# Edge loop of a graph layer: VectorE makes the spread indicator of the pair two ahead before the message of this pair

## The chip, the cores and the metric

One core of a Trainium2 chip runs the whole layer as one program. The metric is the device time of one execution in microseconds; runs are compared by their medians. TensorE (PE), VectorE (DVE), ScalarE (ACT), GpSimd (POOL) and the queue that issues plain transfers (SP) each work through their own list of instructions in order, and they wait for one another on semaphores.

## The reference, cut to what matters

The layer has a message-passing part over 100,000 edges, a global attention part, and a slice-attention part behind both. The change touches the message-passing part alone:

```
filt = silu(edge_attr_20 @ Wf1 + bf1) @ Wf2 + bf2      # per edge, 256 wide
msg  = xn[dst] * filt                                  # rows of the normed nodes, gathered by dst
agg  = segment_sum(msg, src, num_segments=6250)        # added up by src
h    = silu(agg @ Wu1 + bu1) @ Wu2 + bu2
```

## The kernel before, in words

**Tiling.** The edges are sorted by `dst`. They are cut into tiles of 128, two tiles are a pair, four pairs are a chunk (`PAIRS = 4`), and there are 98 chunks, so 392 pairs. The edge loop works pair by pair. The steps of the global attention part are dealt out over the same loop: `along` calls `work(j)` at the end of every pair, and at some of the 56 places of a group this is an extra matmul, activation or vector step (`output`).

**One pair, engine by engine.** Sorted edges need rows of a window of 128 nodes only, so the gather is a matmul. DVE makes a 0/1 matrix `spread` (L1146, `indicate`) by comparing the `dst` ids with the row numbers of the window. PE multiplies it with the window's rows (L954, `gather`), ACT copies the result out (L1083, `gathered`). PE makes the filter of the pair (L964, L966, `filt`), DVE multiplies filter and gathered rows (L1182, `message`). ACT rounds the message to a high half (L1076), DVE makes the low half (L1151, `low_half`). DVE also makes the matrix `same` (L1161, `equal`), which says which edges of a tile have the same `src`; PE multiplies it with both halves (L978, `merge`), so that equal rows of a tile are added up; ACT copies these sums out (L1065); DVE works out which table row each goes to (L1171 and L1174, `out_rows`); and POOL issues one indirect transfer for each tile, which adds 128 rows to a table in memory (L911, `scatter`).

**Tables.** There are four tables, `t % 4` picks one, and a scatter waits until the scatter before it on the same table has landed. All four are in use throughout, before and after the change. `summed`, the buffer that ACT copies into and the scatters read, holds two chunks: `copy_sums` waits until the scatters of the same places two chunks earlier have landed.

**Order on each engine.** All orders are written out by hand. In the turn of pair n, PE does: the gather of pair n+1, the filter of n, one product of the edge attributes' hidden layer (L944, `hidden`), the merge of n-1, then an extra step if this place has one. ACT does: the copy of the gathered rows n+1, the rounding of attributes, the silu (L1057), the high half of n, the copy of the sums of n-1. DVE does: message n, spread n+2, equal of the chunk after, low half n, the low half of attributes in two turns out of four (L1137, `low_attr`), the rows of n-1, then an extra step. The filter's banks, the messages and the `spread` matrices each have two buffers, which alternate from pair to pair. The gather has one bank.

**Waits that the change moves.** `indicate` of pair n+2 waits for the gather of pair n (it reuses its buffer), and for every second pair for the `dst` ids that SP loads (L808). `message` waits for the filter and the gathered rows of its pair and for the merge of pair n-2.

Of the kernel before, what the change touches and what calls it, by code (L numbers as in the profile page):

```python
# [684 lines left out]
def is_first(v):  # L685
    return isinstance(v, int) and v == 0
# [21 lines left out]
def messages_and_attention(nc, sem, sb, g):  # L708
# [87 lines left out]
    with nc.Block() as block:  # L796
# [334 lines left out]
        def _(dve):  # L1131
            V = nc.vector

            def low_attr(c, h):

                dve.wait_ge(attr_rounded, 2 * c + h + 1)
                V.tensor_tensor(attr_parts[64:SPAN, h, :], attr[64:SPAN, h, :],  # L1137
                                attr_parts[64:SPAN, h, :].bitcast(F32), ALU.subtract).then_inc(attr_ready, 1)

            def indicate(c, j):  # L1140

                if j % 2 == 0:
                    dve.wait_ge(drow_in[j // 2], 16 * (c + 1))
                if not (is_first(c) and j < 2):
                    dve.wait_ge(gath_made, PAIRS * c + j - 1)
                V.tensor_scalar(spread[:, j % 2, :], dst_row[:, j // 2, ds(j % 2 * PC, PC)],  # L1146
                                g.window_row[:, ds(PAIRS * c + j, 1)], None, ALU.is_equal).then_inc(spread_ready, 1)

            def low_half(c, j):
                dve.wait_ge(high_ready, PAIRS * c + j + 1)  # L1150
                V.tensor_tensor(msg_low[:, j % 2, :, 0:C], msg[:, j % 2, :, :], msg_high[:, j % 2, :, 0:C].bitcast(F32),  # L1151
                                ALU.subtract).then_inc(low_ready, 1)

            def equal(i, p, j):

                c = 2 * i + p
                if j == 0:
                    dve.wait_ge(row_in[p], 16 * i + 16)
                if not is_first(i):
                    dve.wait_ge(sum_made, PAIRS * (c - 2) + j + 1)  # L1160
                V.tensor_tensor(same[:, p, 2 * j:2 * j + 2, :], src_row[:, p, ds(j * PC, PC)].rearrange("p (t n) -> p t n", n=P),  # L1161
                                g.src_f[:, ds(c * ET + 2 * j, 2)].unsqueeze(2).to_broadcast([P, 2, P]),
                                ALU.is_equal).then_inc(same_ready, 1)

            def out_rows(c, p, j):

                dve.wait_ge(sum_ready, PAIRS * c + j + 1)
                here = ds(c * ET + 2 * j, 2)  # L1170
                V.scalar_tensor_tensor(out=redirect[:, j % 2, :], in0=summed[p][:, ds(2 * j, 2), C], scalar=g.first_limit[:, 0:1],  # L1171
                                       in1=g.to_trash[:, here], op0=ALU.is_gt, op1=ALU.mult).then_inc(redirected, 1)
                dve.wait_ge(redirected, PAIRS * c + j + 1)
                V.tensor_tensor(out_idx[:, here], redirect[:, j % 2, :], g.src_f[:, here], ALU.add).then_inc(out_ready, 1)  # L1174

            def message(c, j):
                dve.wait_ge(gath_copied, PAIRS * c + j + 1)
                dve.wait_ge(late_in[j], 32 * (c + 1))
                dve.wait_ge(filt_made, PAIRS * c + j + 1)
                if not (is_first(c) and j < 2):  # L1180
                    dve.wait_ge(sum_made, PAIRS * c + j - 1)
                V.tensor_tensor(msg[:, j % 2, :, :], fps[j % 2][:].rearrange("p (t c) -> p t c", c=C),  # L1182
                                gathered[:, j, :, :], ALU.mult).then_inc(msg_ready, 1)

            def chunk(i, p, last, work):
                c = 2 * i + p
                for j in range(PAIRS):
                    message(c, j)
                    if j < 2:
                        indicate(c, j + 2)  # L1190
                    elif not last:
                        indicate(c + 1, j - 2)
                    if not last:
                        equal(i + p, 1 - p, j)
                    low_half(c, j)
                    if not last and j % 2 == 0:
                        low_attr(c + 1, j // 2)
                    if j:
                        out_rows(c, p, j - 1)
                    elif not is_first(c):  # L1200
                        out_rows(c - 1, 1 - p, PAIRS - 1)
                    work(j)
# [47 lines left out]
            for j in range(PAIRS):  # L1250
                equal(0, 0, j)
            along(dve, chunk, output)
            out_rows(NCH - 1, 1, PAIRS - 1)

# [935 lines left out]
```

## Time and profile before

| what | us |
|---|---|
| median of 3 runs (2301.31 to 2310.48) | 2307.29 |
| the profiled execution's own time | 2302.29 |
| its span, first to last instruction | 2300.5 |
| edge loop, from the first message to the start of the last | 206.2 to 1772.7 |
| scatters, from the first to the start of the last | 212.5 to 1783.2 |

The span is one execution under the profiler; 1.8 us of its own time lie outside it. Behind the scatters come the node update and the slice attention, which the change leaves as they are. The shares of busy time over the span (PE 84%, DVE 69%, POOL 64%, ACT 59%) mix the edge loop with the stages around it, in which POOL has little to do.

### The profile page before, as it was taken

To read this page: it belongs to the slowest core of one execution; us is meant where nothing else is said; L and a number is where in the kernel's file an instruction comes from. 1 tells how busy PE (TensorE), PEld (TensorE's weight loads), DVE (VectorE), ACT (ScalarE), POOL (GpSimd) and SP (SyncE) were. 2 spreads that over 40 slices of the span, in tenths; PEclk is the share of its full clock that TensorE was granted. 3 is DMA by queue.
4 is the path that set the end of the run, shared out by engine and by line. 5 is a ranking of instruction groups with operands and counts; after the bars stand their busy time and mean duration, and the time that the engine had idled before them with its cause. 6 is when DMAs were issued, how large, how long until landed. Compare 5 with 4: busy or idle time off the path is not lost. (4 is left out here: it accounts for less than half of the span.)

```text
span 2300.5 us, 41215 instructions
## 1 busy us (share of the span) xinstructions
PE 1925.9 (84%) x10226; PEld 1592.2 (69%) x10226; DVE 1593.9 (69%) x3624; ACT 1353.8 (59%) x2428; POOL 1464.5 (64%) x991
## 2 busy tenths in 40 slices
PE   4686899889888988898889888988897486899878
PEld 3465677767766776677677767776776365688668
DVE  6555777777767776777677767777775467899745
ACT  2333766676667666666666666667665364566423
POOL 2122887788788877887788778878887460355400
PEclk9898999999999999999999999999999796899979
DMA  8656888988898889888888898889887881000002
GB/s 293 276 227 175 155 148 147 180 155 150 143 179 149 152 144 176 157 146 147 172 155 149 144 171 159 149 142 181 152 149 123 244 285 55 1 0 0 20 19 94
DMA packets 306121, 337.28 MB, mean 147 GB/s; under 512 B 35430, under 2 KB 269399, under 8 KB 305808
## 3 DMA queue, kind: packets, MB, share of 16 engines
q0 software_dynamic: 112896, 102.81, 37.8%
q1 hardware_dynamic: 187088, 227.31, 32.2%
q10 hardware_dynamic: 5888, 4.40, 0.8%
q8 instruction: 88, 1.44, 0.3%
q14 instruction: 161, 1.32, 0.2%
HBM read 179.32 MB, written 155.07 MB: 145 GB/s over the span
## 5 line engine op out<-in xcount | busy, mean ns | idle before, releaser
L911 POOL DMA_INDIRECT sums<-summed,out_idx x784 | 1261.3, 1609 | 334.3 <-issue 178.8
L966 PE MATMUL bank<-wf,hidT 128*128 128x256 f32 x3136 | 791.1, 380 | 0.0
L966 PEld LDWEIGHTS bank<-wf,hidT 128*128 128x128 f32 x3136 | 541.0, 190 | 52.6
L1057 ACT ACTIVATE hidT<-bank,bf 128x512 f32<-128x512 f32 x392 | 269.4, 687 | 447.8 <-PE bank L944 446.3
L1182 DVE TENSOR_TENSOR msg<-bank,gathered 128x512 f32<-128x512 f32 x392 | 271.1, 692 | 353.7 <-PE bank L966 340.9
L954 PE MATMUL bank<-window,spread 128*128 128x256 f32 x784 | 205.5, 344 | 198.4 <-DVE spread L1146 186.2
L954 PEld LDWEIGHTS bank<-window,spread 128*128 128x128 f32 x784 | 121.9, 189 | 297.0 <-DVE spread L1146 187.5
L1151 DVE TENSOR_TENSOR msg_low<-msg,msg_high 128x512 fp32r<-128x512 f32 x392 | 271.5, 693 | 48.4 <-ACT msg_high L1076 22.5
L964 PE MATMUL bank<-gnn_bf_halves,ones 128*128 128x256 f32 x784 | 295.8, 377 | 0.0
L1083 ACT ACTIVATE gathered<-bank 128x512 f32<-128x512 f32 x392 | 232.6, 593 | 51.9 <-PE bank L954 49.3
L1076 ACT ACTIVATE msg_high<-msg 128x512 fp32r<-128x512 f32 x392 | 246.9, 630 | 20.2 <-DVE msg L1182 19.7
L944 PE MATMUL bank<-attr_parts,wf_parts 84*128 84x512 f32 x392 | 231.0, 589 | 10.6 <-DVE attr_parts L1137 8.2
L1065 ACT ACTIVATE summed<-pair 128x516 f32<-128x516 f32 x392 | 229.3, 585 | 1.1 <-PE pair L978 1.1
L978 PE MATMUL pair<-msg_high,same 128*128 128x258 f32 x784 | 207.7, 286 | 2.0 <-DVE msg_low L1151 1.9
L978 PE MATMUL pair<-msg_low,same 128*128 128x258 f32 x784 | 203.4, 280 | 0.0
L1161 DVE TENSOR_TENSOR same<-src_row,src_f 128x256 fp32r<-128x256 int16 x392 | 162.0, 414 | 0.0
L978 PEld LDWEIGHTS pair<-msg_low,same 128*128 128x128 f32 x784 | 150.2, 192 | 16.9
L1146 DVE TENSOR_SCALAR spread<-dst_row,window_row 128x256 fp32r<-128x256 int16 x392 | 161.0, 411 | 0.0
L978 PEld LDWEIGHTS pair<-msg_high,same 128*128 128x128 f32 x784 | 150.0, 191 | 15.3 <-DVE msg_low L1151 5.5
L964 PEld LDWEIGHTS bank<-gnn_bf_halves,ones 128*128 128x128 f32 x784 | 149.1, 190 | 10.2
L1137 DVE TENSOR_TENSOR attr_parts<-attr,attr_parts 20x512 fp32r<-20x512 f32 x196 | 133.9, 683 | 11.6 <-ACT attr_parts L1072 5.5
L1072 ACT ACTIVATE attr_parts<-attr 84x512 fp32r<-84x512 f32 x196 | 122.1, 623 | 16.6 <-DMA attr<-attr_T 16.6
(327 smaller groups left out, 2847.5 us busy)
## 6 DMA issues: line engine op xcount, KB each, us to landing
window<-xn_halves SPq DMA_DIRECT2D x392, 128.0 KB, 3.6
sums<-gate SPq DMA_DIRECT2D x32, 800.0 KB, 10.0
src_row<-id_rows SPq DMA_DIRECT2D x98, 256.0 KB, 4.5
dst_row<-id_rows SPq DMA_DIRECT2D x196, 128.0 KB
part<-sums SPq DMA_DIRECT2D x48, 512.0 KB, 6.0
attr<-attr_T SPq DMA_DIRECT2D x588, 40.0 KB
xn_halves<-xn_halves SPq DMA_DIRECT2D x7, 1792.0 KB, 6.5
sums<-summed,out_idx POOLq DMA_INDIRECT x784
```

The costliest lines, as they stand in the source:

```text
L911: nc.gpsimd.indirect_dma_start(g.sums_dram[k], bass.IndirectOffsetOnAxis(ap=out_idx[:, ET * c + t:ET * c + t + 1], axis=0), summed[c % 2][ ...
L944: T.matmul(hps[:], g.wf1_parts[:, ds(f * P, P)], attr_parts[:, h, :], start=True, stop=True).then_inc(hid_made, 1)
L954: mm = T.matmul(gps[:, ds(t * C, C)], spread[:, j % 2, ds(t * P, P)], window[:, j, :], start=True, stop=True)
L964: T.matmul(out, g.ones2[:], g.bf2[:], start=True, stop=False)
L966: mm = T.matmul(out, hidT[:, j // 2, f, ds((2 * (j % 2) + t) * P, P)], g.wf2[:, f, :], start=False, stop=f == CB - 1)
L978: mm = T.matmul(sps[:, t, 0:XW], same[:, p, 2 * j + t, :], half[:, j % 2, t, :], start=k == 0, stop=k == 1)
L1057: A.activation(hidT[:, h, f, :], hps[:], ACT.Silu, bias=g.bf1[:, f:f + 1]).then_inc(hid_ready, 1)
L1065: A.activation(summed[p][:, ds(2 * j, 2), :], sps[:, :, 0:XW], ACT.Copy).then_inc(sum_ready, 1)
L1076: A.activation(msg_high[:, j % 2, :, 0:C], msg[:, j % 2, :, :], ACT.Copy).then_inc(high_ready, 1)
L1083: A.activation(gathered[:, j, :, :], gps[:].rearrange("p (t c) -> p t c", c=C), ACT.Copy).then_inc(gath_copied, 1)
L1151: V.tensor_tensor(msg_low[:, j % 2, :, 0:C], msg[:, j % 2, :, :], msg_high[:, j % 2, :, 0:C].bitcast(F32), ALU.subtract).then_inc(low_read ...
L1182: V.tensor_tensor(msg[:, j % 2, :, :], fps[j % 2][:].rearrange("p (t c) -> p t c", c=C), gathered[:, j, :, :], ALU.mult).then_inc(msg_read ...
```

## The change

In DVE's turn of a pair, `indicate` is called ahead of `message` and no longer behind it. Nothing else is edited: the same instructions run on every engine, with the same waits, and the orders of the other engines stay.

```
             def chunk(i, p, last, work):
                 c = 2 * i + p
                 for j in range(PAIRS):
-                    message(c, j)
                     if j < 2:
                         indicate(c, j + 2)
                     elif not last:
                         indicate(c + 1, j - 2)
+                    message(c, j)
                     if not last:
                         equal(i + p, 1 - p, j)
                     low_half(c, j)
```

## Rows read from the trace of the kernel before

**Rows 1.** Page, costliest groups: busy us, mean ns, idle before, its releaser.

```profile
L911 POOL DMA_INDIRECT sums<-summed,out_idx x784 | 1261.3, 1609 | 334.3 <-issue 178.8
L1182 DVE TENSOR_TENSOR msg<-bank,gathered 128x512 f32<-128x512 f32 x392 | 271.1, 692 | 353.7 <-PE bank L966 340.9
L954 PE MATMUL bank<-window,spread 128*128 128x256 f32 x784 | 205.5, 344 | 198.4 <-DVE spread L1146 186.2
L1151 DVE TENSOR_TENSOR msg_low<-msg,msg_high 128x512 fp32r<-128x512 f32 x392 | 271.5, 693 | 48.4 <-ACT msg_high L1076 22.5
L1146 DVE TENSOR_SCALAR spread<-dst_row,window_row 128x256 fp32r<-128x256 int16 x392 | 161.0, 411 | 0.0
```

**Rows 2.** Timeline of a pair: start us, us, engine, line, idle before and releaser.

```profile
999.68 0.74 PE L954 MATMUL bank<-window,spread 128*128 128x256 f32 x2
...
1001.35 1.03 PE L966 MATMUL bank<-wf,hidT 128*128 128x256 f32 x4
1001.46 0.16 DVE L1174 TENSOR_TENSOR out_idx<-redirect,src_f 128x2 f32 x1
...
1002.03 0.59 PE L944 MATMUL bank<-attr_parts,wf_parts 84*128 84x512 f32 x1
...
1002.59 0.69 DVE L1182 TENSOR_TENSOR msg<-bank,gathered 128x512 f32<-128x512 f32 x1 [0.97 <-PE bank L966]
...
1002.81 0.28 PE L978 MATMUL pair<-msg_low,same 128*128 128x258 f32 x1
1003.19 0.34 DVE L1146 TENSOR_SCALAR spread<-dst_row,window_row 128x256 fp32r<-128x256 int16 x1
1003.31 0.63 ACT L1076 ACTIVATE msg_high<-msg 128x512 fp32r<-128x512 f32 x1
...
1003.45 0.42 DVE L1161 TENSOR_TENSOR same<-src_row,src_f 128x256 fp32r<-128x256 int16 x1
...
1003.76 0.50 PE L954 MATMUL bank<-window,spread 128*128 128x256 f32 x2 [0.67 <-DVE spread L1146]
...
1003.97 0.69 DVE L1151 TENSOR_TENSOR msg_low<-msg,msg_high 128x512 fp32r<-128x512 f32 x1
```

**Rows 3.** The lines of message and spread: ns min/median/max, first and last start.

```profile
L1182 DVE TENSOR_TENSOR msg<-bank,gathered x392: 677/692/693, 206.2 to 1772.7; 128x512 f32<-128x512 f32 x196
...
L1146 DVE TENSOR_SCALAR spread<-dst_row,window_row x392: 342/346/689, 196.4 to 1766.9; 128x256 fp32r<-128x256 int16 x196
```

**Rows 4.** Line of the scatters, the same columns.

```profile
L911 POOL DMA_INDIRECT sums<-summed,out_idx x784: 1538/1540/2061, 212.5 to 1783.2; - x196
```

**Rows 5.** Waits of the whole span: us in total, times, longest us.

```profile
POOL sums L911 <- issue: 178.8, 585, 0.6
...
POOL sums L911 <- DVE out_idx L1174: 111.9, 90, 23.4
...
POOL sums L911 <- ACT summed L1065: 23.4, 75, 0.9
...
POOL sums L911 <- DMA sums<-summed,out_idx: 20.1, 34, 2.8
```

**Rows 6.** POOL's timeline, single scatters.

```profile
980.23 1.92 POOL L911 DMA_INDIRECT sums<-summed,out_idx  x1 [0.30 <-issue]
...
991.78 2.06 POOL L911 DMA_INDIRECT sums<-summed,out_idx  x1 [0.30 <-issue]
994.15 1.54 POOL L911 DMA_INDIRECT sums<-summed,out_idx  x1 [0.30 <-issue]
```

**Rows 7.** Busy time by stretch, scatters alone: stretch, length, POOL busy (count), clock, DMA share.

```profile
928.00:1009.00 81.00, 68.08 (x42) 1.00 0.89 155
```

**Rows 8.** Busy time by stretch, all engines: PE, PEld, DVE, ACT, POOL, clock, DMA share.

```profile
206.00:1776.00 1570.00, 1370.01 (x7117) 1142.85 (x7115) 1117.32 (x2657) 1051.63 (x1826) 1253.77 (x780) 1.00 0.86 155
```

**Rows 9.** DVE's timeline, a message with little idle time before it.

```profile
990.32 0.69 DVE L1182 TENSOR_TENSOR msg<-bank,gathered 128x512 f32<-128x512 f32 x1 [0.39 <-PE bank L966]
```

**Rows 10.** Page, DMA issues: count, size, median us to landing.

```profile
src_row<-id_rows SPq DMA_DIRECT2D x98, 256.0 KB, 4.5
```

More of the change, by code:

```diff
@@ L1187, in chunk @@
                 for j in range(PAIRS):
-                    message(c, j)
                     if j < 2:
@@ L1192, in chunk @@
                         indicate(c + 1, j - 2)
+                    message(c, j)
                     if not last:
```

## The prediction

> **What bounds the kernel now.** I read the page's costliest groups first, because the change is in one loop and those rows give each of its instructions with the wait in front of it. In the loop two waits face each other [rows 1]. DVE idles 353.7 us ahead of its 392 messages, nearly all of it for PE's filter. PE idles 198.4 us ahead of its gathers, 186.2 us of it for DVE's spread. Each waits for the other once in a pair.
>
> The timeline of one pair shows why [rows 2]. The filter ends at 1002.38 and the message starts at 1002.59. Only behind it does DVE make the spread, from 1003.19 to 1003.53. PE has meanwhile finished the hidden product and the merge, at 1003.09, and stands idle 0.67 us until the gather can start at 1003.76. DVE had nothing to do from 1001.62, the end of the row numbers, to 1002.59. The spread that PE waits for needs nothing that the message makes: its buffer was free once the gather two pairs earlier was done, which had run at 999.68 for 0.74 us.
>
> So the loop's period is a ring: filter, message, spread, gather, filter. From the first and the last message it is (1772.7 - 206.2) / 391 = 4.006 us for a pair [rows 3]. PE ran at full clock, 1.00 in this stretch, which is the 2.4 GHz level [rows 8].
>
> Then I read the engine that the ring does not name. POOL's line and the waits in front of it [rows 4, 5] show that it has almost no room: a scatter takes 1.609 us in the mean [rows 1], and between two of them there are 178.8 / 585 = 0.306 us of issue, in which it waits for nothing. Two scatters for a pair are 2 x (1.609 + 0.306) = 3.83 us, of a period of 4.006. This is the number that decides.
>
> **The change part by part.** No instruction is added or removed, and no transfer is new. One instruction of DVE with its two waits goes ahead of another.
>
> PE's wait for the spread goes. The spread of pair n+2 is then made at the end of DVE's turn for n-1, in the idle time ahead of message n; in the pair shown it would run from about 1001.7 to 1002.1 and stand ready 1.0 us before PE ends its merge. PE alone would need 4.006 - 186.2/392 = 4.006 - 0.475 = 3.53 us for a pair.
>
> DVE: its work for a pair is 4.006 - 353.7/392 = 4.006 - 0.902 = 3.10 us, spread included. But the two instructions behind the message, spread and equal, covered the 0.66 us that ACT needs for the high half; with equal alone there the low half is no earlier than before, for it started at 1003.97 and the high half ended at 1003.94 [rows 2]. So from message to low half nothing shrinks, and the spread's mean of 0.411 us [rows 1] adds in front: 3.10 + 0.41 = 3.51 us. The cover is the idle time ahead of the message. It is 0.90 us in the mean and shorter than the spread in some pairs, 0.39 us in one [rows 9]; there the message comes a little late, which the two buffers of filter and message let PE absorb. If there were no cover at all, the message would be 0.41 us late in each pair, 161 us over the loop, and that is the first rival's term.
>
> The two waits of the spread now stand in front of message, equal, low half and rows, and so in front of PE's merge and POOL's scatter. The wait for the gather of pair n is over about 2 us earlier (1000.42 against 1002.59 at the message) [rows 2]. The wait for the `dst` ids: SP issues a half chunk of them about two pairs ahead of its use, 8 us at 4.0 us for a pair, and the like load of `src` ids lands in 4.5 us [rows 10]; the spread moves ahead by the message and its wait, some 1.5 us, so 2 us of cover are left. I cost both waits at nothing; the upper end, a late load in each of 98 chunks by 1 us, is 98 us. SP's own waits for the spread end earlier, not later, and POOL's queue is not passed.
>
> POOL: with PE at 3.53 and DVE at 3.51 us, its 3.83 us become the longest. Sums are kept for two chunks, so PE and ACT can run up to some eight pairs ahead; then ACT's copy of the sums waits for a landed scatter, and the loop goes at POOL's rate. What POOL now loses is idle time beyond the issue gap. From its first start to its last end are 1783.2 + 1.5 - 212.5 = 1572.3 us [rows 4]. The busy part is 1261.3 us; the idle part is 334.3 - 23.4 = 310.9 us, without the wait ahead of the first [rows 1, 5]; of that 783 x 0.306 = 239.6 us are issue. So only 71 us can go, though PE loses 186 us of waiting.
>
> How long is a scatter when none waits? Bounds: all at the median of 1.540 us, 783 x 1.846 = 1445 us; all pairs like 1.54 and 1.92 us, both seen [rows 6], a mean of 1.73 and 783 x 2.036 = 1594 us. I take the stretch from 928 to 1009, in which POOL already runs scatter upon scatter: 68.08 / 42 = 1.621 us [rows 7], so 783 x 1.927 = 1509 us. I add what the waits for an earlier landing hold beyond issue, 20.1 - 34 x 0.306 = 9.7 us [rows 5], since four tables stay four. The sum is 1519 us in place of 1572.3, a gain of 53 us.
>
> **A rule weighed.** The spread takes 346 ns in the median but up to 689, and its mean is 411 [rows 1, 3]; a scatter takes 1.540 us in the median but up to 2.061 [rows 4]. They seem to hold each other up by parts of an instruction. The Trainium skill's page "SBUF — State Buffer", section "Who interferes with whom", says that a VectorE instruction in a two-port mode, `tensor_scalar` among those that can be, and GpSimd share a port pair, and that whoever comes second is blocked for the whole of the other's instruction. By that rule a spread that meets a running scatter would wait for its end, and this change would put that wait ahead of the message; the row's largest excess, 0.34 us, is far below a scatter's 1.54, so the trace doesn't bear out the whole length. By the row the spread stays at 0.41 us and is hidden; by the rule the result is the fourth rival's.
>
> **The rivals.**
> - The message is the bound: DVE's new order makes it late by the spread each time, and PE waits for that. For it: idle times as short as 0.39 us [rows 9]. Against: 0.90 us in the mean. PE gains 0.475 and loses 0.411 in a pair, 0.064 x 392 = 25 us: 2277 us.
> - Scatters shrink to 1.54 us, because DVE's work falls on other moments. Then 1445 + 10 = 1455 us, a gain of 117 us: 2185 us. For it: the median. Against: the stretch at 1.621.
> - Slower: scatters stretch. Loop and POOL run in step, so each pair could meet DVE's low half at the same bad moment: 1.54 and 1.92 us for ever. 1594 + 10 = 1604 us, a loss of 32 us: 2334 us. It decides from a mean of (1572.3 - 9.7) / 783 - 0.306 = 1.69 us on. Against: landings vary, which moves the phase about.
> - Slower, by a blocked spread: a scatter runs 1.6 of 1.9 us, so a spread would wait 0.84 x 0.8 = 0.67 us in the mean. DVE then needs 3.10 + 0.35 + 0.67 = 4.12 us for a pair, 0.11 x 392 = 45 us lost: 2347 us. Against: the maximum of 689 ns.
> - No change: another wait, a late window or `dst` load, takes the spread's place at the gather: 2302 us. The DMA engines are 0.86 busy in the loop [rows 8] and would be about 0.86 x 1572 / 1519 = 0.89; a scatter's landing is rarely waited for [rows 5].
>
> **How the numbers follow.** The sum is against the profiled execution's own time, 2302.3 us, which is 5 us under the median of the runs: 2302.3 - 53 = 2249 us. I give the forecast 0.60, with 2231 (71 us gained) to 2270 as its own range; the message as bound 0.15; short scatters 0.10; stretched scatters 0.06; the blocked spread 0.03; no change 0.06. What a measurement of this kernel can tell from no change is 0.5%, about 11.5 us. Faster by more: 0.60 + 0.15 + 0.10 less some 0.04 at their upper edge, 0.81. Within: 0.06 + 0.04 and a little of the stretched case, 0.11. Slower: 0.08. The range from 2190 to 2293 holds the forecast, the late message, and a part of the short scatters, and leaves out both slow cases and no change.
>
> **What the profile after would show.** Right, step by step: PE's idle time ahead of the gather falls from 198.4 to under 40 us; the spread starts ahead of the message by the timeline; DVE's idle time moves off the message to the rows or stays partly there; POOL's waits for row numbers (111.9 us) nearly vanish but for the first 23.4; "issue" is the releaser of almost all 784 scatters; ACT's copy of the sums begins to wait for landed scatters; the last scatter starts near 1730 us. Wrong: a scatter's mean above 1.69 us; a message that idles little while POOL still waits for row numbers; waits of the spread for `dst` ids; or an idle gather that names another releaser.

## The result, and the profile after

The changed kernel takes 2241.17 us (median, 2240.39 to 2243.45) against 2306.32 us before (four runs, the three above among them): a ratio of 0.972, 95% interval 0.9699 to 0.9741, so 65 us or 2.8% faster. The prediction was 2249 us, 2190 to 2293. The profiled execution took 2241.27 us, with a span of 2239.3.

The page's costliest groups of the changed kernel, columns as in [rows 1]:

```profile
L911 POOL DMA_INDIRECT sums<-summed,out_idx x784 | 1257.0, 1603 | 269.7 <-issue 200.2
...
L1151 DVE TENSOR_TENSOR msg_low<-msg,msg_high 128x512 fp32r<-128x512 f32 x392 | 273.0, 696 | 170.6 <-ACT msg_high L1076 124.0
L1182 DVE TENSOR_TENSOR msg<-bank,gathered 128x512 f32<-128x512 f32 x392 | 267.5, 682 | 83.4 <-PE bank L966 56.2
...
L954 PE MATMUL bank<-window,spread 128*128 128x256 f32 x784 | 193.9, 329 | 72.8 <-issue 35.1
...
L1146 DVE TENSOR_SCALAR spread<-dst_row,window_row 128x256 fp32r<-128x256 int16 x392 | 158.6, 405 | 47.9 <-issue 34.4
```

Against [rows 1], DVE's idle time ahead of the messages has fallen from 353.7 to 83.4 us, and PE's ahead of the gathers from 198.4 to 72.8. DVE has a new idle time ahead of the low half, 170.6 us for 48.4, of which 124.0 us end with ACT's high half: the spread no longer covers ACT's rounding. POOL's scatters cost what they did, 1603 ns for 1609.

The timeline of one pair of the changed kernel, columns as in [rows 2]:

```profile
904.52 0.33 DVE L1146 TENSOR_SCALAR spread<-dst_row,window_row 128x256 fp32r<-128x256 int16 x1
...
904.72 0.28 PE L978 MATMUL pair<-msg_low,same 128*128 128x258 f32 x1
904.78 0.68 DVE L1182 TENSOR_TENSOR msg<-bank,gathered 128x512 f32<-128x512 f32 x1
904.91 0.50 PE L954 MATMUL bank<-window,spread 128*128 128x256 f32 x2
...
905.30 1.54 POOL L911 DMA_INDIRECT sums<-summed,out_idx  x1 [0.30 <-issue]
...
905.38 0.41 DVE L1161 TENSOR_TENSOR same<-src_row,src_f 128x256 fp32r<-128x256 int16 x1
905.49 0.63 ACT L1076 ACTIVATE msg_high<-msg 128x512 fp32r<-128x512 f32 x1 [0.17 <-issue]
906.16 0.69 DVE L1151 TENSOR_TENSOR msg_low<-msg,msg_high 128x512 fp32r<-128x512 f32 x1 [0.37 <-issue]
```

The gather starts at 904.91, right behind the merge; the spread for it was made in the turn before. The one that DVE makes at 904.52 is for the next turn's gather. DVE then idles 0.37 us ahead of the low half, which starts just behind the end of the high half at 906.12; for this one the profile names "issue".

POOL's line of the changed kernel, and then its waits over the whole span with those of ACT's copy of the sums and of the spread:

```profile
L911 POOL DMA_INDIRECT sums<-summed,out_idx x784: 1538/1541/2055, 215.3 to 1717.4; - x196
```

```profile
POOL sums L911 <- issue: 200.2, 656, 0.6
...
PE bank L954 <- issue: 35.1, 30, 4.2
...
POOL sums L911 <- DVE out_idx L1174: 33.2, 32, 23.1
...
PE bank L954 <- DVE spread L1146: 28.4, 43, 1.3
...
POOL sums L911 <- DMA sums<-summed,out_idx: 22.9, 56, 1.8
...
ACT summed L1065 <- DMA sums<-summed,out_idx: 22.5, 17, 2.6
```

These rows show where the time came from and where the gain stopped. The wait for row numbers, 111.9 us in [rows 5], is 33.2, of which 23.1 lie ahead of the first scatter. From the first start to the last end POOL needs 1717.4 + 1.5 - 215.3 = 1503.6 us, against 1572.3 [rows 4]. Of that 783 x 0.305 us (200.2 / 656) = 239 us are issue and 1257 are scatters: some 8 us are left in which POOL waits for anybody.

Busy time by stretch, columns as in [rows 8], and two scatters of POOL's timeline from the second stretch:

```profile
209.00:1691.00 1482.00, 1374.17 (x7117) 1131.53 (x7115) 1121.36 (x2656) 1048.66 (x1825) 1233.66 (x769) 0.99 0.89 163
1691.00:1719.00 28.00, 0.00 (x0) 0.00 (x0) 0.38 (x2) 0.60 (x1) 23.39 (x16) 0.50 0.64 71
```

```profile
1711.87 1.54 POOL L911 DMA_INDIRECT sums<-summed,out_idx  x1 [0.30 <-issue]
1713.72 1.54 POOL L911 DMA_INDIRECT sums<-summed,out_idx  x1 [0.30 <-issue]
```

PE ends its loop at about 1690 and POOL works on all but alone for 28 us. There every scatter takes 1.54 us; over the whole loop the mean is 1.60.

### The profile page after: what moved, and what is told of

It is laid out like the page before. It is cut to its first block and busy times, and to the rows that moved or that the text cites. A ratio compares the mean times of both kernels' runs of the same rounds, so it can differ in the third digit from the quotient of the medians.

```text
span 2239.3 us, 41180 instructions
## 1 busy us (share of the span) xinstructions
PE 1935.3 (86%) x10226; PEld 1585.3 (71%) x10226; DVE 1598.9 (71%) x3624; ACT 1351.2 (60%) x2428; POOL 1460.3 (65%) x991
## 3 DMA queue, kind: packets, MB, share of 16 engines
q1 hardware_dynamic: 187088, 227.31, 33.5%
## 5 line engine op out<-in xcount | busy, mean ns | idle before, releaser
L911 POOL DMA_INDIRECT sums<-summed,out_idx x784 | 1257.0, 1603 | 269.7 <-issue 200.2
L1151 DVE TENSOR_TENSOR msg_low<-msg,msg_high 128x512 fp32r<-128x512 f32 x392 | 273.0, 696 | 170.6 <-ACT msg_high L1076 124.0
L1182 DVE TENSOR_TENSOR msg<-bank,gathered 128x512 f32<-128x512 f32 x392 | 267.5, 682 | 83.4 <-PE bank L966 56.2
L954 PE MATMUL bank<-window,spread 128*128 128x256 f32 x784 | 193.9, 329 | 72.8 <-issue 35.1
L1083 ACT ACTIVATE gathered<-bank 128x512 f32<-128x512 f32 x392 | 231.9, 592 | 40.9 <-PE bank L954 32.8
L944 PE MATMUL bank<-attr_parts,wf_parts 84*128 84x512 f32 x392 | 222.5, 568 | 34.2 <-DVE attr_parts L1137 21.8
L1065 ACT ACTIVATE summed<-pair 128x516 f32<-128x516 f32 x392 | 229.5, 585 | 22.6 <-DMA sums<-summed,out_idx 22.5
L944 PEld LDWEIGHTS bank<-attr_parts,wf_parts 84*128 84x128 f32 x392 | 75.4, 192 | 86.8 <-issue 55.1
```

Of the source, the lines that this page charges most:

```text
L911: nc.gpsimd.indirect_dma_start(g.sums_dram[k], bass.IndirectOffsetOnAxis(ap=out_idx[:, ET * c + t:ET * c + t + 1], axis=0), summed[c % 2][ ...
L944: T.matmul(hps[:], g.wf1_parts[:, ds(f * P, P)], attr_parts[:, h, :], start=True, stop=True).then_inc(hid_made, 1)
L954: mm = T.matmul(gps[:, ds(t * C, C)], spread[:, j % 2, ds(t * P, P)], window[:, j, :], start=True, stop=True)
L1065: A.activation(summed[p][:, ds(2 * j, 2), :], sps[:, :, 0:XW], ACT.Copy).then_inc(sum_ready, 1)
L1083: A.activation(gathered[:, j, :, :], gps[:].rearrange("p (t c) -> p t c", c=C), ACT.Copy).then_inc(gath_copied, 1)
```

## The experiments

Theory A: before, the ring of filter, message, spread and gather set the loop; after, POOL's row of scatters does. Theory F, formed from the scatters that stretch while DVE works: DVE instructions with two operands in SBUF hold them up. Rivals stand in the expectations. Ratios are to the kernel before on the same chip; it took 2305 to 2309 us on the chips used, so times of different runs compare to some 3 us.

**The spread one place later still** (edit to the kernel before):

```
-                    indicate(...)            # pair two ahead
                     if not last:
                         equal(i + p, 1 - p, j)
+                    indicate(...)
                     low_half(c, j)
```

> The kernel before with the spread one place later still, behind equal: 0.414 us more from the message to the spread. Theory A, the ring of filter, message, spread and gather set the loop before: PE waited for the spread at 287 of 784 gather products, about three pairs in four, so 0.414 x 290 = 120 us to 0.414 x 392 = 162 us are added: 2425 to 2467 us. Rival E, the place of the spread did not matter and the gain came from the order of something else on DVE: 2300 to 2320 us.

2372.04 us, ratio 1.0284 (1.0266 to 1.0301). Rival E falls. The ring holds in sign, but 65 us is about half of the smallest cost expected. The page's rows of this run, and two of DVE's timeline:

```profile
L954 PE MATMUL bank<-window,spread 128*128 128x256 f32 x784 | 203.0, 341 | 268.9 <-DVE spread L1146 232.0
...
L1146 DVE TENSOR_SCALAR spread<-dst_row,window_row 128x256 fp32r<-128x256 int16 x392 | 139.9, 357 | 0.0
```

```profile
1003.30 0.42 DVE L1161 TENSOR_TENSOR same<-src_row,src_f 128x256 fp32r<-128x256 int16 x1
1003.64 0.35 DVE L1146 TENSOR_SCALAR spread<-dst_row,window_row 128x256 fp32r<-128x256 int16 x1
```

PE's idle time ahead of the gather rose from 198.4 us [rows 1] to 268.9, by 70 us, and the time by 65. Two terms of the expectation were too large. In this trace the spread starts 0.34 us behind equal's start, not its full 0.42 us, for the two overlap; and at its new place it waits less for POOL, 357 ns in the mean for 411. That leaves 0.34 - 0.05 = 0.29 us for a pair, 112 us over 392. The rest of the way to 65 stays open: that in pairs with extra work PE comes to the gather late anyway is an argument, which no run tests.

**Half of each scatter**, on both kernels (`n` stands for the tile's number, `ET * c + t`):

```
-    IndirectOffsetOnAxis(ap=out_idx[:, n:n + 1], axis=0), summed[c % 2][:, t, 0:C]
+    IndirectOffsetOnAxis(ap=out_idx[0:64, n:n + 1], axis=0), summed[c % 2][0:64, t, 0:C]
```

> The kernel before, with the same cut: each scatter adds only 64 of its 128 rows, half of the sums is left out. Theory A, before the change the ring of filter, message, spread and gather set the loop and POOL had room: 2290 to 2303 us, less only the some 9 us by which POOL trailed PE at the end. Rival C, the ring was slow because scatters held up the spread (mean 411 ns for a median of 346): 0.065 us in 392 pairs, 25 us less on top, 2265 to 2280 us.

> The changed kernel, but each scatter adds only the first 64 of its 128 rows; the other half of the sums is left out. Theory A, POOL's row of scatters sets the loop after the change: a scatter gets shorter, POOL's issue stops binding, and the loop falls to what PE and DVE need, 3.53 to 3.65 us for a pair: 2140 to 2190 us. Rival B, PE and DVE are by now at their own limit of 3.78 us for a pair and POOL only trails by 27 us at the end: 2214 us, the trail gone and no more.

Before: 2298.91 us, ratio 0.9964 (0.995 to 0.9978), as theory A has it; rival C falls. After: 2192.60 us, ratio 0.9506 (0.949 to 0.9521), 21 us under rival B's 2214 and 3 us over theory A's range. The scatters' rows, before and then after, the latter with the lines of its scatters and messages:

```profile
L911 POOL DMA_INDIRECT sums<-summed,out_idx x784 | 1171.2, 1494 | 417.7 <-DVE out_idx L1174 232.0
```

```profile
L911 POOL DMA_INDIRECT sums<-summed,out_idx x784 | 1170.4, 1493 | 308.9 <-issue 182.4
```

```profile
L911 POOL DMA_INDIRECT sums<-summed,out_idx x784: 1400/1407/1922, 212.4 to 1667.1; - x196
```

```profile
L1182 DVE TENSOR_TENSOR msg<-bank,gathered x392: 671/685/694, 206.4 to 1656.3; 128x512 f32<-128x512 f32 x196
```

Much the same relief, 90 and 87 us, gives 6 us where the ring binds and 49 us where POOL does. With half scatters the change itself is worth 2298.91 - 2192.60 = 106 us, with whole ones 65: the difference is what POOL keeps back. The loop of the changed kernel then stands at 3.71 us for a pair, from messages at 206.4 and 1656.3, so PE and DVE are a close second bound.

**The low half of the attributes first**, with whole and with half scatters:

```
+                    if not last and j % 2 == 0:
+                        low_attr(c + 1, j // 2)
                     low_half(c, j)
-                    if not last and j % 2 == 0:
-                        low_attr(c + 1, j // 2)
```

> The changed kernel with DVE's low half of the attributes ahead of the low half of the message, where DVE now waits for ACT 124 us in all. Theory A, POOL binds: that wait shrinks by half or more and the time stays, 2233 to 2247 us. Rival B, DVE's turn binds: the wait that goes is gained, 2180 to 2200 us.

> The changed kernel with both 64 of 128 rows in each scatter (half of the sums left out) and DVE's low half of the attributes ahead of the message's. With half the rows alone it took 2192.6 us, and DVE waited 133 us for ACT's high half. Theory A, with POOL relieved DVE's turn is the next limit: the moved instruction now pays, 2150 to 2180 us, where with whole scatters it paid nothing. Rival H, PE's own work is the next limit: 2187 to 2198 us.

With whole scatters 2245.22 us, ratio 0.9727 (0.9708 to 0.9745): nothing gained. With half scatters 2146.97 us, ratio 0.9308 (0.9293 to 0.9324), 46 us under the run without the move and 3 us under theory A's range. The waits of the run with whole scatters show what became of it:

```profile
POOL sums L911 <- issue: 209.6, 687, 0.6
ACT summed L1065 <- DMA sums<-summed,out_idx: 138.9, 110, 3.7
...
DVE msg_low L1151 <- ACT msg_high L1076: 64.1, 115, 2.9
```

With whole scatters DVE's wait for the high half went from 124.0 to 64.1 us, not quite to the half expected, and ACT's wait for landed scatters from 22.5 to 138.9. A gain of DVE's turn is given back at the buffer of sums as long as POOL binds. With POOL relieved PE's own work is not the next limit (rival H); the order in DVE's turn is. There DVE's wait for the high half went from 132.7 to 65.3 us, and PE's for the attributes that DVE makes from 23.1 to 8.5; the run does not part the two.

**Fewer bytes on the DMA engines:**

```
-    sp.dma_start(window[:, j, :].bitcast(F32), g.xhl_dram[ds(base, P), :])
+    n = P if is_first(c) else 16
+    sp.dma_start(window[0:n, j, :].bitcast(F32), g.xhl_dram[ds(base, n), :])
```

> The changed kernel, but from the second chunk on each window load brings 16 of its 128 rows, so most gathered rows are stale; everything else runs. This takes some 44 MB of 337 off the DMA engines. Theory A, POOL's issue is the bound: 2235 to 2247 us. Rival D, the DMA engines, 0.9 busy in the loop, are the bound or stretch the scatters: 2200 us or less, and a scatter's mean under 1.58 us.

2240.59 us, ratio 0.9708 (0.9692 to 0.9724). SP's queue moved 182.81 MB in place of 227.31 and a scatter's mean stayed; a line was added, so the scatter is L912 here:

```profile
q1 hardware_dynamic: 143632, 182.81, 27.5%
...
L912 POOL DMA_INDIRECT sums<-summed,out_idx x784 | 1258.1, 1605 | 269.8 <-issue 205.9
```

Rival D falls.

**What stretches a scatter.** The first run takes one operand of the low half from PSUM and no longer from SBUF; the second besides makes the low half of the attributes for 64 of 512 columns only. From here on the code leaves out how operands are reshaped:

```
-    V.tensor_tensor(msg_low..., msg[:, j % 2, :, :], msg_high..., ALU.subtract)
+    V.tensor_tensor(msg_low..., fps[j % 2], msg_high..., ALU.subtract)   # fps: a PSUM bank
# second run, besides:
-    V.tensor_tensor(attr_parts[64:SPAN, h, :], attr[64:SPAN, h, :], ...)
+    V.tensor_tensor(attr_parts[64:SPAN, h, 0:64], attr[64:SPAN, h, 0:64], ...)
```

> The changed kernel, but the low half of a message is made from the filter's bank and not from the message, so its value is another; the instruction keeps its size and reads one operand from SBUF in place of two. Theory F, DVE instructions with two operands in SBUF hold up a scatter while it reads its row numbers, the low half above all: a scatter's mean falls from 1.603 to 1.57 us or less, and with it POOL's row by 25 us or more: 2205 to 2220 us. Rival G, the stretched scatters come from DMA traffic or from DVE's work as such: mean at 1.60 us, 2236 to 2247 us.

> As the run before, and the low half of the attributes is made for 64 of 512 columns only, so the other columns keep the rounded value: the two long instructions of DVE with two operands in SBUF are gone. Theory F: a scatter's mean falls to 1.56 us or less, and 784 x 0.04 = 33 us or more go: 2192 to 2212 us, where PE and DVE begin to bind. Rival G: a scatter's mean stays at 1.60 us and the time at 2236 to 2247 us.

2215.97 us, ratio 0.9608 (0.9592 to 0.9624), and 2204.92 us, ratio 0.9559 (0.9543 to 0.9575). The scatters' rows of the two:

```profile
L911 POOL DMA_INDIRECT sums<-summed,out_idx x784 | 1230.4, 1569 | 271.8 <-issue 195.4
```

```profile
L911 POOL DMA_INDIRECT sums<-summed,out_idx x784 | 1219.1, 1555 | 273.2 <-issue 204.8
```

The low half kept its length (692 ns for 696) and DVE its order in the first run; only where an operand comes from changed, and the mean fell from 1603 to 1569 ns. Theory F holds, rival G falls. The second run also takes work from DVE, so it is no such clean test.

The kept traces show the hold-up itself. Two pairs of the changed kernel's timeline, a scatter that starts during a low half and one that starts during a message:

```profile
902.89 0.69 DVE L1151 TENSOR_TENSOR msg_low<-msg,msg_high 128x512 fp32r<-128x512 f32 x1 [0.36 <-ACT msg_high L1076]
...
903.05 1.95 POOL L911 DMA_INDIRECT sums<-summed,out_idx  x1 [0.30 <-issue]
```

```profile
897.28 0.68 DVE L1182 TENSOR_TENSOR msg<-bank,gathered 128x512 f32<-128x512 f32 x1
897.49 1.54 POOL L911 DMA_INDIRECT sums<-summed,out_idx  x1 [0.30 <-issue]
```

In the first the low half has 0.53 us left when the scatter starts, and the scatter takes 0.41 us more than 1.54. Over the whole trace 63 scatters start at least 0.1 us into a low half with at least 0.15 us of it left. All 63 are stretched, by what is left of the low half less 0.127 us (median): such a scatter is held until DVE's instruction ends. The same is so for all 88 that meet equal and all 32 that meet the low half of the attributes, which read two operands from SBUF too. None of the 101 that meet a message, which has one operand in PSUM, takes over 20 ns more. In the run with one input, 1 of 108 that meet the low half does.

**A version that keeps the whole computation.** The message is left in the filter's bank:

```
-    V.tensor_tensor(msg[:, j % 2, :, :], fps[j % 2], gathered[:, j, :, :], ALU.mult)
+    V.tensor_tensor(fps[j % 2], fps[j % 2], gathered[:, j, :, :], ALU.mult)
     # ACT's high half and DVE's low half read fps[j % 2] too
# scalar equal:
-    V.tensor_tensor(same[:, p, 2 * j:2 * j + 2, :], src_row[...], g.src_f[...] broadcast, ALU.is_equal)
+    for t in range(2):
+        V.tensor_scalar(same[:, p, 2 * j + t, :], src_row[...], g.src_f[:, one column], None, ALU.is_equal)
```

PE fills a bank again only behind the merge of its pair, which waits for the low half, so no wait is added.

> The changed kernel with the whole computation kept, but the message stays in the filter's PSUM bank: DVE multiplies in place, ACT rounds from there, and the low half has one operand in SBUF and one in PSUM. Theory F with A (two operands in SBUF hold up a scatter, scatters set the loop): a scatter's mean near 1.57 us as in the run with one input, 2210 to 2225 us. Rival I, writing the bank costs DVE or ACT more than it gives POOL: 2236 us or more.

> As the run before, with DVE's low half of the attributes ahead of the message's. Theory A, POOL still binds with scatters of 1.57 us: no further gain, within 6 us of the run before. Rival B, DVE's turn binds by now: 10 us or more below it.

> The message in the bank, and equal made by two instructions of one tile each with the id as a scalar for each partition, so that it too has one wide operand in SBUF. Theory F: a scatter's mean falls by some 0.01 us more, 5 to 10 us off the run with the message in the bank. Rival G, an instruction more on DVE in each pair and a form that waits for POOL as the spread does: 5 us or more slower than it.

> All three together. Theory A with F: POOL's row is the sum, so as the run with scalar equal, within 6 us. Rival B: with the wait for ACT filled the extra instruction is paid from DVE's slack and the time is 10 us or more lower than with scalar equal alone.

2220.71 us, ratio 0.9622 (0.9604 to 0.964); with the attributes first 2217.53 us, 0.9614 (0.9594 to 0.9633); with scalar equal 2207.30 us, 0.9559 (0.9543 to 0.9575); with all three 2208.38 us, 0.9574 (0.9554 to 0.9593). Rival I falls, and so does rival G of scalar equal. The scatters' mean was 1578 ns with the message in the bank, a little above the 1.57 us expected, and scalar equal gave 13 us where 5 to 10 were expected: its scatters fell by 17 ns, not 10. The moved attributes pay nothing in either pair, as theory A says; rival B falls. The scatters' row of the fastest, the message in the bank with scalar equal:

```profile
L911 POOL DMA_INDIRECT sums<-summed,out_idx x784 | 1223.8, 1561 | 274.1 <-issue 189.8
```

It beats the changed kernel by 34 us and the one before by 4.4%. Scatters (of the profiled execution) and time (the median) go together, each against the changed kernel:

| kernel | scatters, us | less by | time, us | less by |
|---|---|---|---|---|
| changed | 1257.0 | | 2241.17 | |
| attributes first | 1261.4 | -4.4 | 2245.22 | -4.1 |
| few window rows | 1258.1 | -1.1 | 2240.59 | 0.6 |
| message in the bank | 1237.3 | 19.7 | 2220.71 | 20.5 |
| low half, one input | 1230.4 | 26.6 | 2215.97 | 25.2 |
| bank and attributes first | 1232.7 | 24.3 | 2217.53 | 23.6 |
| all three | 1223.9 | 33.1 | 2208.38 | 32.8 |
| bank and scalar equal | 1223.8 | 33.2 | 2207.30 | 33.9 |
| low half and attributes | 1219.1 | 37.9 | 2204.92 | 36.3 |
| half scatters | 1170.4 | 86.6 | 2192.60 | 48.6 |

That is theory A in its plainest form: down to 1219 us of scatters, each microsecond of scatter is one of the kernel, to within 2 us. At half scatters it is no longer so, for there PE and DVE bind.

## Why the prediction was right, point by point

**The ring** was the bound before. Shown from both sides: a spread made later costs 65 us, scatters made shorter give 6.

**PE's wait for the spread** fell to 28.4 us, from 186.2 [rows 1]. All idle time ahead of the gather is 72.8 us, where I had named 40, and its largest releaser is now "issue", 35.1 us in 30 waits. Another releaser stood among my signs of being wrong; at 35 us for 186 it did not undo the step, and what those 30 waits are was not tried.

**DVE.** That nothing shrinks from message to low half was right: from the start of one to that of the other it is 1.38 us in both timelines. But the idle time that stays I put at the message and the rows, and it came ahead of the low half, 170.6 us. The estimates of 3.53 us for PE and 3.51 for DVE were too low as a joint limit: with POOL relieved the loop stands at 3.71 us. They are means of each engine alone; that a pair which is long on one engine is not offset by a pair which is short on the other is the likely reason, as an argument. It did not change the forecast, because POOL's 3.83 lies above either.

**POOL binds.** The step was right and its size 15 us off: 1503.6 us for my 1519. The mis-sized term is the scatter's mean, taken as 1.621 us from a stretch and measured as 1.603. Some 8 us of waiting were left, for my 9.7. "Issue" was the releaser of 656 scatters, not of almost all 784.

**What is left of the sum.** POOL's row gained 1572.3 - 1503.6 = 68.7 us. The first scatter starts 2.8 us later (215.3 for 212.5), and from the last scatter's end to the end of the span it is 520.3 us for 515.7. 68.7 - 2.8 - 4.6 = 61.3, which is the difference of the spans, 2300.5 - 2239.3 = 61.2. My sum took the 53 us of POOL's row for the whole: it was 15 us short there and left out 7 us of loss at the two ends, so that it came within 8 us is in part luck. (The medians lie 65 us apart because the profiled execution before was 4 us under its median.) PE stood idle for 28 us ahead of the next stage with a granted clock of 0.50, the 1.2 GHz level, but that it costs the 4.6 us wasn't tried.

**How POOL binds** was put too simply. I expected ACT's waits for landed scatters to slow the loop to POOL's rate; they come to 22.5 us. From its messages (209.3 to 1687.5) the loop went at 3.78 us for a pair, close to the 3.71 with POOL relieved and to POOL's 3.82. So the buffer fills late and POOL mostly just trails, by 28 us at the end. Where DVE's turn got shorter ACT's wait rose, most of all with the attributes first, to 138.9 us.

**The rivals.** The late message and the slow cases are out. The short scatters came in part, and only where an operand was moved. For the blocked spread: its maximum is 686 ns and its mean 405, so a spread is held up by parts of a scatter, as in [rows 3], and for it the rule of whole instructions is not borne out. The trace of before says which part: 129 spreads that start 0.4 to 0.7 us behind the start of a scatter take 520 ns in the median, 29 that start within its first 0.4 us take 345.

**The rule that did matter** is another of the same section. Scatters fell from 1603 to 1569 ns when the low half read one operand from PSUM. The Trainium skill, page "SBUF — State Buffer", section "Who interferes with whom", says that a VectorE instruction with two SBUF inputs contends with a GpSimd instruction that reads SBUF. The runs agree as to which instructions matter, if the scatter counts as such a GpSimd instruction, which is inferred from them. How long it lasts is read from the trace: to the end of VectorE's instruction, 0.46 us at most among the scatters counted above. So the length that the prediction found not borne out for the spread does hold the other way round, for a scatter that meets such an instruction.

## What to carry to other kernels

Where two engines wait for each other once in a turn, look for the third that waits for nobody, and add up its row without its idle time: that, and not the wait which goes, is the gain. Here PE's wait fell by 158 us and 65 came out, because GpSimd had 71 us of room. When a move pays nothing, try it again with the suspected bound relieved; the same edit gave nothing with whole scatters and 46 us with half ones.

## What the runs showed of the hardware

- An indirect accumulating transfer of 64 rows takes POOL 1.407 us in the median and one of 128 rows 1.540 (from the lines of the two runs), with 0.305 us of issue between two that wait for nothing else. Half the rows save 9%. An estimate by a straight line through these two medians puts 1.27 us of the cost as fixed.
- A scatter is stretched by what DVE reads, not by how much the DMA engines move: 44 MB less changed its mean by 2 ns, one operand in PSUM by 34. A scatter that starts well into an instruction with two operands in SBUF is held until that ends (63 of 63 for the low half), and one that starts in the message, with one operand in PSUM, is not (0 of 101).
- A product left in its PSUM bank costs DVE nothing to speak of: writing it there took 693 ns in the mean, against 682 into SBUF in the changed kernel and 692 in the one before.
